# A routed two-layer kernel: set-up ahead of group 0, a norm moved to the scalar engine, and 16 scatters moved to the tile stage

## What was changed

In the set-up, DVE makes `w1b` ahead of norm 1 of group 0, and TensorE transposes it ahead of `aggregate(0)`. Ten filler matmuls (`busy`) become six, at other places and in another bank. ACT normalizes groups 1 to 4 as well, which DVE did. `aggregate(2)` and `sum_squares(1)` move into group 0. In the loop DVE places the adjacency and takes the sums of squares ahead of the statistics of norm 2. POOL issues the 16 scatters of second choices of groups 0 to 3 one in every third tile, from tile 16 on, and no longer two in each of eight groups.

```diff
-        SECONDS_FROM = 3
+        SECONDS_FROM = 16
...
         def q_bank(g):
 
-            return 1 if g == 1 else QR_BANK
+            return 2 if g == 1 else QR_BANK
...
+        def rstd1_of(g):
+            return rstd1[:, cols(g)] if g < STATS_FROM else powers[:, g - STATS_FROM + 1, 2, :]
...
             pow_rms0()
+            pow_ln1(2)
             pow_rms(1)
-            pow_ln1(2)
             pow_ln1(3)
...
-                if 0 <= 2 * (s - SECONDS_FROM) < SECOND_GROUPS * JT:
-                    second(2 * (s - SECONDS_FROM))
-                    second(2 * (s - SECONDS_FROM) + 1)
...
             for i in range(NT):
                 if LAST_FIRSTS <= i < LAST_FIRSTS + JT:
                     dispatch(G - 1, i - LAST_FIRSTS, 0)
+                n = (i - SECONDS_FROM) // 3
+                if i % 3 == SECONDS_FROM % 3 and 0 <= n < SECOND_GROUPS * JT:
+                    second(n)
                 write_tile(i)
...
             def busy(count):
 
                 for _ in range(count):
-                    pe.matmul(bank(QR_BANK, 0, P), ones[:], ones[:], start=True, stop=True)
+                    pe.matmul(bank(SM_BANK, 0, P), ones[:], ones[:], start=True, stop=True)
...
             pe.wait_ge(pool_consts, 2)
-            busy(5)
+            busy(1)
             pe.wait_ge(b1_loaded, 16)
             pe.matmul(bank(0, 0, H), ones[0:1, :], b1_row, start=True, stop=False)
+            busy(1)
             pe.wait_ge(w1_loaded, 16)
             pe.matmul(bank(0, 0, H), minus_ones[:], w1g, start=False, stop=True).then_inc(setup_pe, 1)
             busy(2)
+            setup_w1_t()
             aggregate(0)
-            setup_w1_t()
-            busy(3)
             setup_quad()
             setup_turns()
             pe.wait_ge(setup_act, 2)
             quadratic(0)
             pe.wait_ge(pool_consts, 4)
+            busy(2)
+            sum_squares(0)
             aggregate(1)
-            sum_squares(0)
+            setup_w2_t()
             quadratic(1)
-            setup_w2_t()
             spread(0)
-            sum_squares(1)
             for s in range(G):
                 if s > 0:
                     first_layer(s, range(C))
                 else:
                     first_layer(0, (0, 1))
+                    sum_squares(1)
                     setup_gate()
                     first_layer(0, (2, 3))
-                    aggregate(2)
                     pe.wait_ge(setup_dve, 8)
...
                 second_layer(s, 1)
+                if s == 0:
+                    aggregate(2)
                 residual(s, 2)
...
             act.activation(table_warm[:], ones[:, 0:1], ACT.Silu)
+            act.wait_ge(eps_loaded, 16)
+            act.activation(eps_ident[:], ident[:], ACT.Identity, scale=eps_col[:, 0:1]).then_inc(eps_ready, 1)
 
             act.wait_ge(w1_loaded, 16)
             act.dma_start(wg[:], f_wg).then_inc(gate_loaded, 16)
             act.dma_start(vec_rows[:], vectors).then_inc(gate_loaded, 16)
-            act.wait_ge(eps_loaded, 16)
-            act.activation(eps_ident[:], ident[:], ACT.Identity, scale=eps_col[:, 0:1]).then_inc(eps_ready, 1)
...
             def norm1(g):
-                act.wait_ge(shift_ready, g - STATS_FROM + 1)
+                act.wait_ge(shift_ready, g)
                 act.wait_ge(xn_ready, g)
-                act.wait_ge(agg_done, g - 2)
+                after(act, agg_done, g - 2)
...
+            turn_w1()
             copy_agg(0)
-            turn_w1()
+            take_quad()
+            norm1(1)
             copy_agg(1)
             turn_w2()
             act.wait_ge(setup_dve, 4)
             for s in range(G):
                 for c in range(C):
                     silu(s, c)
-                    if s == 0 and c == C - 1:
-                        copy_agg(2)
-                if live(s + 3) and s + 3 >= STATS_FROM:
+                if s == 0:
+                    norm1(2)
+                    copy_agg(2)
+                if live(s + 3):
                     norm1(s + 3)
...
             place_adj(0)
+            setup_w1()
             norm1(0)
-            setup_w1()
             stats1_of(1)
             place_adj(1)
             norm1(1)
+            setup_wg()
             product(0)
-            setup_wg()
             mean_square(0)
             setup_rows()
+            scale_agg(0)
             product(1)
-            scale_agg(0)
+            stats1_of(2)
             mean_square(1)
-            stats1_of(2)
+            norm1(2)
             place_adj(2)
-            norm1(2)
             setup_w2()
...
                     take_x2(s - 1)
-                    stats2_of(s - 1)
+                if live(s + 4):
+                    place_adj(s + 4)
                 if live(s + 1):
                     mean_square(s + 1)
                 if live(s - 1):
+                    stats2_of(s - 1)
                     moments2_of(s - 1)
                 if live(s + 3):
                     norm1(s + 3)
-                if live(s + 4):
-                    place_adj(s + 4)
```

More of the change, by code:

```diff
@@ L747, in turn_w1, with take_quad @@
                 act.copy(spare[:, 3 * H:4 * H], ps[:, 1, :]).then_inc(setup_act, 1)
+            def take_quad():
                 act.wait_ge(setup_pe, 3)
@@ L775, in norm1 @@
             def norm1(g):
-                act.wait_ge(shift_ready, g - STATS_FROM + 1)
+                act.wait_ge(shift_ready, g)
                 act.wait_ge(xn_ready, g)
-                act.wait_ge(agg_done, g - 2)
+                after(act, agg_done, g - 2)
                 for j in range(JT):
                     m = act.activation(xn[:, g % 3, j, :], xs[:, g * JT + j, :], ACT.Identity,
-                                       bias=xn_shift[:, g % 2, j:j + 1],
-                                       scale=powers[:, g - STATS_FROM + 1, 2, j:j + 1])
+                                       bias=xn_shift[:, g % 2, j:j + 1], scale=rstd1_of(g)[:, j:j + 1])
                 m.then_inc(xn_ready, 1)
+            turn_w1()
             copy_agg(0)
-            turn_w1()
+            take_quad()
+            norm1(1)
             copy_agg(1)
@@ L849, in norm1 @@
                     dve.wait_ge(rstd1_ready, g + 1)
-                    after(dve, agg_done, g - 2)
+                else:
+                    dve.wait_ge(powers_ready, g - STATS_FROM + 1)
+                after(dve, xn_ready, g - 1)
+                if g == 0:
                     for j in range(JT):
-                        t = g * JT + j
-                        m = dve.tensor_scalar(xn[:, g % 3, j, :], xs[:, t, :], mv1[:, t, 0:1], rstd1[:, t:t + 1],
+                        m = dve.tensor_scalar(xn[:, 0, j, :], xs[:, j, :], mv1[:, j, 0:1], rstd1[:, j:j + 1],
                                               ALU.subtract, ALU.mult)
@@ L856, in norm1 @@
                 else:
[L857 to L860, removed]
+                    dve.scalar_tensor_tensor(xn_shift[:, g % 2, :], mv1[:, cols(g), 0], -1.0, rstd1_of(g),
                                              ALU.mult, ALU.mult).then_inc(shift_ready, 1)
```

## The program it belongs to

```python
# 128 graphs of 64 nodes, D = 128, H = 512, E = 8 experts, top 2; all float32
def _L0_gnn_ref(x, adjacency, epsilon, W1, b1, rms_weight, W2, b2):
    agg = epsilon * x + jnp.einsum('bnm,bmd->bnd', adjacency, x)
    h = jnp.einsum('bnd,dh->bnh', agg, W1) + b1
    h = jax.nn.silu(_rmsnorm(h, rms_weight))
    return jnp.einsum('bnh,hd->bnd', h, W2) + b2

def _L0_ffn_ref(x, Wg, bg, W1, b1, W2, b2):
    top_w, top_i = jax.lax.top_k(xf @ Wg + bg, TOP_K)
    top_w = jax.nn.softmax(top_w, axis=-1)
    ...
    for e in range(E):
        h = jax.nn.gelu(xf @ W1[e] + b1[e], approximate=False)
        out = out + w_dense[:, e:e + 1] * (h @ W2[e] + b2[e])

x = x + _L0_gnn_ref(_layernorm(x), adj, ...)
x = x + _L0_ffn_ref(_layernorm(x), ...)
```

## Where the time went without the edit

| | |
|---|---|
| median of three runs | 472.8 us |
| profiled execution, its time | 473.18 us |
| its span | 471.4 us |
| PE busy | 460.0 us (98%) |
| DVE busy | 353.2 us (75%) |
| ACT busy | 280.5 us (60%) |
| POOL busy | 268.4 us (57%) |

### Profiler output for the unedited kernel

How to read it: one execution, slowest core, us unless ns; L and a number is a source line. 1 busy time by engine, 2 the same in 40 slices (tenths; PEclk the granted TensorE clock), 3 DMA queues, 4 the chain that set the end, 5 groups by cost and what they waited for, 6 DMA issues and landing times.

```text
span 471.4 us, 13939 instructions
## 1 busy us (share of the span) xinstructions
PE 460.0 (98%) x3651; PEld 416.1 (88%) x3651; DVE 353.2 (75%) x1487; ACT 280.5 (60%) x874; POOL 268.4 (57%) x276
## 2 busy tenths in 40 slices
PE   8999999999999999899999999999999999999995
PEld 6677777777777776799999999999999999999995
DVE  6698888888887696798876766666577666666672
ACT  2232555544444433577777777777777777777773
POOL 3212677877777555667765555544267455544554
PEclk9999999999999999999999999999999999999998
DMA  6996222221222211335454444432156443343210
GB/s 206 353 304 206 57 70 71 69 70 57 65 62 60 71 32 41 77 88 152 130 140 128 139 134 120 121 94 85 41 144 169 126 110 109 99 114 107 76 39 13
DMA packets 47234, 51.23 MB, mean 109 GB/s; under 512 B 8185, under 2 KB 37538, under 8 KB 47160
## 3 DMA queue, kind: packets, MB, share of 16 engines
q1 hardware_dynamic: 37632, 31.44, 24.9%
q0 software_dynamic: 8240, 18.29, 11.3%
q10 hardware_dynamic: 1288, 0.62, 0.4%
HBM read 30.22 MB, written 21.49 MB: 110 GB/s over the span
## 4 chain that ended last, share of the span: by engine, by line
PE 87%; DVE 6%; issue 2%; POOL 2%; ACT 1%; POOLq 0%; DVEq 0%
PE ps L710 27%; PE ps L695 27%; PE ps L616 9%; PE ps L602 9%; PE ps L688 3%; PE ps L568 3%; PE ps L576 2%; PE ps L609 2%; PE ps L592 1%; PE ps L583 1%; DVE stats L838 1%; PE ps L527 1%; POOL dispatched_rows L466 1%; DVE xn L853 1%; DVE sum_sq L882 1%
## 5 line engine op out<-in xcount | busy, mean ns | idle before, releaser
L814 ACT ACTIVATE gelu_t<-ps,block_w 128x128 f32<-128x128 f32 x568 | 162.0, 368 | 35.2 <-PE ps L695 34.8
L695 PE MATMUL ps<-slot_t,block_w 128*128 128x128 f32 x1136 | 150.2, 275 | 1.0 <-ACT slot_t L808 1.0
L710 PE MATMUL ps<-experts,gelu_t 128*128 x1136 | 150.3, 275 | 0.4 <-ACT gelu_t L814 0.3
L695 PEld LDWEIGHTS ps<-slot_t,block_w 128*128 128x128 f32 x1136 | 138.1, 192 | 1.2 <-ACT slot_t L808 1.2
L710 PEld LDWEIGHTS ps<-experts,gelu_t 128*128 128x128 f32 x1136 | 138.3, 192 | 0.8 <-issue 0.8
L482 POOL DMA_INDIRECT out_y<-slot_rows x71 | 70.6, 994 | 63.3 <-DVE slot_rows L1198 51.1
L478 POOL DMA_INDIRECT forwarded_rows<-slot_rows x71 | 70.8, 997 | 52.2 <-DVE slot_rows L1184 43.5
L466 POOL DMA_INDIRECT dispatched_rows<-payload,row_idx x80 | 78.7, 984 | 22.6 <-issue 21.9
L1089 DVE COPY block_w<-experts 128x644 f32 x142 | 70.3, 495 | 2.1 <-issue 2.1
L616 PE MATMUL ps<-w2e,hidden 128*128 128x136 f32 x512 | 69.7, 279 | 0.0
L616 PEld LDWEIGHTS ps<-w2e,hidden 128*128 128x128 f32 x512 | 63.9, 190 | 0.0
(11 more groups left out here) (153 smaller groups left out, 472.0 us busy)
## 6 DMA issues: line engine op xcount, KB each, us to landing
slot_rows<-forwarded_rows SPq DMA_DIRECT2D x63, 131.0 KB, 2.1
slot_rows<-dispatched_rows SPq DMA_DIRECT2D x79, 67.0 KB, 2.0
xs<-in_x SPq DMA_DIRECT2D x16, 256.0 KB, 6.0
xs_t<-in_x_t SPq DMA_DIRECT2D x16, 256.0 KB, 3.1
experts<-in_f_w SPq DMA_DIRECT2D x16, 256.0 KB, 5.2
adj_in<-in_adj_t SPq DMA_DIRECT2D x16, 128.0 KB, 4.4
dispatched_rows<-payload,row_idx POOLq DMA_INDIRECT x80, 2.4
forwarded_rows<-pad_rows SPq DMA_DIRECT2D x9, 131.0 KB
```

The lines of the kernel that those rows point to most:

```text
L695: mm = pe.matmul(bank((2 * i + c // 2) % FH_BANKS, c % 2 * SLOTS, SLOTS), block_w[:, i % BLOCKS, c * P:(c + 1) * P], slot_t[:, i % 2, :], ...
L710: mm = pe.matmul(bank(Y_BANK + i % 2, 0, P), gelu_t[:, i % 2, c, :], experts[:, bass.ds(at + (OW2 + c * P), P)], start=(c == 0), stop=(c = ...
L814: act.activation(gelu_t[:, i % 2, c, :], ps[:, (2 * i + c // 2) % FH_BANKS, c % 2 * SLOTS:(c % 2 + 1) * SLOTS], ACT.Gelu, bias=block_w[:, ...
```

## Timing with the edit

The edit hardly moved the run time (+0.24%).

The changed kernel takes 474.06 us, median of 29 runs (473.64 to 477.81); the kernel before, measured beside it, 473.21 us, median of 30 runs. The medians lie 0.85 us apart. The ratio is 1.0024, with a 95% interval of 1.0016 to 1.0032, which is 1.1 us slower, where 2.9 us faster was forecast. The profiled execution of the changed kernel took 473.68 us, with a span of 471.9 us.

What follows compares the result with a forecast made beforehand. The prediction took TensorE to bound the kernel nearly everywhere. Gains of 2.2 and 1.1 us made 3.3 us, less 0.4 us for a slow early pace, giving 469.9 us, range 468.4 to 472.0.

Steps and rivals of the forecast that it cites:

- TensorE bounds the group and tile stages, and changes of order there are worth nothing: Group and tile stages: TensorE is busy throughout (80.00 and 100.00 us), so the group loop's three changes of order gain nothing.
- the sum: Whole kernel: 2.2 us ahead of group 0 plus 1.1 us of wait make 3.3 us, less 0.4 us.
- First layer 2.2 us earlier: Ahead of group 0: earlier weight matmuls 0.7 us, fewer fillers 0.8 us, aggregate out of the chain 0.7 us.
- The wait of 1.1 us for agg_r goes: Placed ahead of group 0: DVE's backlog causes TensorE's 1.1 us wait; giving four blocks to ACT should remove it.
- 0.4 us off for a slower pace early on: Set-up: TensorE idles more early on and may run its first matmuls longer at the slow pace, costing 0.4 us.
- the two larger terms: Gains expected ahead of group 0: about 2.2 us from the shorter chain and 1.1 us from the wait for agg_r.
- The 16 scatters hide, because the last is issued ten tiles before second choices begin: Tile stage: scatters cost POOL about 1 us in every third 1.9 us tile, the last at tile 61, so they hide.
- The way to the other side is a start that waits for loads, 473.8 us: Start waits for loads, TensorE slow until past 15 us, ACT normalizes late: 473.8 us; chance of slower 0.05.

## Afterwards

### Why the prediction was wrong

**The main cause.** The change makes TensorE's and POOL's work end 3.66 us earlier and then gives back more than that in the DRAIN, the instruction with which POOL closes its program and behind which all engines meet. The 16 second-choice scatters in the tile stage lengthen it from 3.82 to 7.98 us. Moving those scatters alone, in the kernel before, cost 4.3 us (477.38 against 473.06 us, DRAIN 7.98 us). All of the change without that move took 469.94 us, 3.1 us faster, with a DRAIN of 3.82 us. The ratios of these two kernels to the kernel before, 0.9936 and 1.0088, multiply to 1.0023; 1.0024 was measured for the whole change.

**"TensorE bounds the group and tile stages, and changes of order there are worth nothing": right where it was read, wrong at the end of the groups.** From 60 to 140 us and from 200 to 300 us TensorE is busy all the time, before and after. From 140 to 180 us it was busy for 39.29 of 40 us before and 39.88 after; a wait of 0.7 us for DVE's `prod` at 176 us is gone. TensorE's lead grew from 2.45 us in group 12 to 3.50 us at the first tile, a gain of about 1 us for which the sum had no term. With the scatters put back it grew by 1.04 us as well, so it comes from the rest of the change; which part of that brings it was not tested.

**"First layer 2.2 us earlier": right in mechanism, a little large.** It starts at 17.95 instead of 19.81 us, 1.86 us. The Gram matrix came 2.29 us earlier and the power of group 0 2.43 us earlier. Then 0.55 us was lost, because TensorE was still in the transposes of W2 and in the next group's quadratic product when the power was ready.

**"The wait of 1.1 us for agg_r goes": right, but it was worth less.** It is not among the waits of the changed kernel. It stood at 41 us, behind group 0 and not in the stretch ahead of it, where the prediction put it. TensorE's lead grew there by 0.71 us, from 1.86 to 2.57 us at the first layer of group 2.

**"0.4 us off for a slower pace early on": the other way.** The two big weight matmuls are as slow as before (2.07 and 1.92 us where they were 2.07 and 2.08). But TensorE changes to its fast pace 2 us earlier: the eight matmuls of 128 columns that start at 8.8 us in both kernels took 1.16 us after the change and 1.91 us before.

**The sum.** It gave 2.9 us for everything but the scatters, and the kernel with the scatters put back won 3.1 us. The agreement is in part luck: the two larger terms were 0.3 and 0.4 us too large, the 0.4 us taken off were not lost, and the gain of 1 us at the end of the groups was not in it. In that run, too, the first layer started at 18.39 us, 0.44 us later than in the changed kernel, whose set-up it shares.

**"The 16 scatters hide, because the last is issued ten tiles before second choices begin": this is the step that failed.** It asked only whether TensorE or a load would wait for them, and none does. It took for granted that the time between the last matmul and the end of the kernel, 5.3 us of the span before, is a constant. It is not: most of it is the DRAIN of 3.82 us, and moving the 16 scatters, the last of which lies about 150 us ahead of it, made that 7.98 us.

**"The way to the other side is a start that waits for loads, 473.8 us": wrong reason, nearly the right time.** A load held TensorE up for 0.3 us once (1.07 us in the kernel with the scatters in every second tile, whose set-up is the same), and the fast pace was there by 9 us, not past 15. That the figure comes near the 474.06 us is chance.

**What the DRAIN is not, and what stays open.** It does not wait for data or instructions: SyncE had seen every store land and waited another 5.4 us at the barrier, and the profile shows no DMA packet in that time. It does not end at a moment of its own, nor does more time for POOL shorten it: with 3.5 us more matmul work in tiles 80 to 95 it started 3.5 us later and was 7.98 us long again. It does not grow with the number of scatters moved: with 8 of 16 it took 9.94 us and the kernel 476.22 us. A plain count of scatters does not set it: with four more scatters in the group stage it was 7.98 us. The place of the scatters does: the same 16 in every second tile and no longer in every third gave 9.21 us. Whether that is their order or the closer timing that comes with it was not separated. What POOL does in the DRAIN was not found. The Trainium skill, Perfetto Trace Analysis, section "DMA Instruction — SWDGE (GPSIMD)", says that the record of such a DMA ends when the last of its two processors has written its last descriptor, and that the processors finish the instruction after that. Here the record of a scatter at the end is 0.98 us long, and its data lands about 2.1 us after its start. No run here shows whether the processors work on behind the record, or whether such work makes up the DRAIN.

### What to carry to other kernels

When a change moves DMAs on POOL, compare not only the stages but also the end: the last matmul, the last store, and the DRAIN of each engine at the closing barrier, which the busy shares leave out and the chain of waits shows only in part. A gain that shows in the start of the last matmul and not in the span has been given back there. Measure parts of a change by themselves before believing the sum: here a gain of 3.1 us was ready to be had, hidden under 4.3 us of a move that seemed free. And before a stage is called full, read it to its end: here the windows up to 140 us were, and 1 us lay behind them.

### What the runs showed of the hardware that was not expected

POOL's closing DRAIN took 3.82, 3.82, 7.98, 7.98, 7.98, 7.98, 9.21 and 9.94 us in the eight kernels. Kernels whose POOL program places the second-choice scatters alike agree within 0.01 us, though their last scatters start up to 3.9 us apart. The four values belong to none moved (twice), all 16 in every third tile (four times), all 16 in every second tile, and 8 of 16.

POOL also halts now and then between two scatters, with its data ready. In the tiles a scatter normally follows 0.92 us behind the one before. In the kernel before the idle time was 2.19 us at tile 33, 1.72 us at tile 97, and longest at tile 127 of 142 (start, duration; in brackets the idle time before it):

```profile
439.94 0.98 POOL L482 DMA_INDIRECT out_y<-slot_rows  x1 [0.92 <-DVE slot_rows L1198]
444.23 0.98 POOL L482 DMA_INDIRECT out_y<-slot_rows  x1 [3.31 <-issue]
445.51 1.01 POOL L482 DMA_INDIRECT out_y<-slot_rows  x1 [0.30 <-issue]
```

In the changed kernel there is one of 2.49 us, at tile 111; its data was ready at 407.04 us, and the release named in the row is that of a later tile:

```profile
405.94 0.98 POOL L485 DMA_INDIRECT out_y<-slot_rows  x1 [0.62 <-issue]
409.42 1.04 POOL L485 DMA_INDIRECT out_y<-slot_rows  x1 [2.49 <-DVE slot_rows L1206]
```

The following scatters run 0.30 us apart and catch up, so TensorE never feels such a halt. These two are the same halt. Counted from POOL's last power operation, at about 200 us, it stands ahead of the 134th scatter in all eight kernels, whether that is tile 127 (none moved), 119 (8 of 16 moved) or 111 (all moved). Four more scatters ahead of that operation did not shift it. Its length goes against that of the DRAIN: idle times of 3.31, 2.49, 2.15 and 1.75 us go with DRAINs of 3.82, 7.98, 9.21 and 9.94 us. Why was not found. It is tempting to see in the longer DRAIN a halt that has slid past the last scatter. No run shows that, and the halt that all eight kernels share lies ahead of the last scatter in each of them.

The granted clock is 1.00, the 2.4 GHz level, in the profile's rows for the first 13 us of both kernels, yet two matmuls of 512 columns took 2.07 us there and four of them 1.98 us at 18 us. That 1.00 is not a measurement of the whole stretch: the trace holds no value of the granted clock ahead of 11.14 us in the kernel before and 8.71 us in the changed one. At those two moments the pace doubles: matmuls of 128 columns start 0.21 us apart until then and 0.11 us apart after it. In both kernels TensorE had been busy from 1.65 us on.
